# Graph attention with routed experts on one core: dummy products during the first loads, group 0 normalised ahead of the weight copies, and the routing seed moved

**Profile.** How to read it: one execution, slowest core, us unless ns; L and a number is a source line. 1 busy time by engine, 2 the same in 40 slices (tenths; PEclk the granted TensorE clock), 3 DMA queues, 4 the chain that set the end, 5 groups by cost and what they waited for, 6 DMA issues and landing times.

```text
span 455.6 us, 11418 instructions
## 1 busy us (share of the span) xinstructions
PE 372.8 (82%) x2965; PEld 347.3 (76%) x2966; DVE 259.4 (57%) x997; ACT 224.3 (49%) x564; POOL 259.4 (57%) x283
## 2 busy tenths in 40 slices
PE   2779879877866868952999999994399999999991
PEld 1558758656755757852999999994299999999991
DVE  2599999998787766730444444442044444444451
ACT  1358856575652644430545555552055555555540
POOL 5123124856872147777777666666037665776663
PEclk9999999999877876995999999998589999999996
DMA  3254325544654514946998877846667676676610
GB/s 99 81 162 133 113 81 147 180 141 151 194 189 165 152 37 151 274 172 206 312 297 280 261 257 257 274 169 202 173 192 223 213 237 216 209 232 219 227 35 0
DMA packets 75546, 83.34 MB, mean 183 GB/s; under 512 B 10564, under 2 KB 60111, under 8 KB 75504
## 3 DMA queue, kind: packets, MB, share of 16 engines
q1 hardware_dynamic: 66032, 61.58, 44.3%
q0 software_dynamic: 9472, 21.26, 13.3%
HBM read 36.06 MB, written 28.94 MB: 143 GB/s over the span
## 4 chain that ended last, share of the span: by engine, by line
PE 47%; DVE 18%; issue 13%; POOL 8%; DMA 5%; SPq 4%; ACT 3%; POOLq 0%; DVEq 0%; ACTq 0%
PE bank L487 23%; PE bank L497 11%; POOL out_dram L1027 6%; PE bank L364 5%; DVE h L678 3%; DVE stats L668 2%; DMA shared<-in_adj_dram 2%; ACT R L546 2%; DVE R L731 2%; PE bank L410 2%; PE bank L412 2%; POOL sorted_rows L1005 2%; SPq L296 1%; DVE shared L708 1%; PE bank L418 1%
## 5 line engine op out<-in xcount | busy, mean ns | idle before, releaser
L487 PE MATMUL bank<-xT,w_t 128*128 128x128 f32 x1280 | 173.8, 280 | 2.5 <-issue 1.0
L487 PEld LDWEIGHTS bank<-xT,w_t 128*128 128x128 f32 x1280 | 160.0, 197 | 3.7 <-issue 3.6
L927 DVE TENSOR_TENSOR prob<-em,bank 128x256 f32<-128x256 f32 x160 | 67.4, 421 | 134.1 <-ACT em L612 99.5
L612 ACT ACTIVATE em<-bank 128x256 f32<-128x256 f32 x160 | 61.3, 384 | 110.8 <-PE bank L487 106.3
L1027 POOL DMA_INDIRECT out_dram<-R x80 | 78.6, 982 | 54.5 <-issue 30.6
L497 PE MATMUL bank<-W,prob 128*128 x640 | 98.1, 277 | 2.4 <-DVE prob L927 1.3
L1027 POOL DMA_INDIRECT sorted_rows<-R x80 | 78.7, 984 | 31.6 <-issue 27.4
L497 PEld LDWEIGHTS bank<-W,prob 128*128 128x128 f32 x640 | 84.5, 193 | 3.0 <-issue 3.0
L996 POOL TENSOR_TENSOR rstd<-var_eps,half_neg 128x4 f32<-128x4 f32 x32 | 32.6, 1028 | 85.0 <-DVE var_eps L684 85.0
L1005 POOL DMA_INDIRECT sorted_rows<-R,ROW x64 | 64.7, 1012 | 18.4 <-issue 17.5
L364 PE MATMUL bank<-ident,R 128*128 128x128 f32 x224 | 37.9, 296 | 44.0 <-DMA R<-sorted_rows 25.5
(11 more groups left out here) (124 smaller groups left out, 371.5 us busy)
## 6 DMA issues: line engine op xcount, KB each, us to landing
R<-sorted_rows SPq DMA_DIRECT2D x160, 130.0 KB
w_t<-W SPq DMA_DIRECT2D x80, 256.0 KB, 2.4
W<-in_L_ffn_w_dram SPq DMA_DIRECT2D x48, 128.0 KB, 3.1
sorted_rows<-pad SPq DMA_DIRECT2D x34, 130.0 KB, 2.3
R<-in_x_dram SPq DMA_DIRECT2D x16, 256.0 KB, 3.0
shared<-in_adj_dram SPq DMA_DIRECT2D x16, 256.0 KB, 3.8
sorted_rows<-R POOLq DMA_INDIRECT x80
out_dram<-R POOLq DMA_INDIRECT x80
```

Source lines behind the costliest of these rows:

```text
L487: ins = nc.tensor.matmul(H[k][:, m * P:(m + 1) * P], w_t[:, par, k, m * P:(m + 1) * P], xT[:, par, k * P:(k + 1) * P], start=True, stop=True)
L612: nc.scalar.activation(sil[:, k % 2, :], H[k][:, 0:HC * P], ACT.Silu).then_inc(silu_ready, 1)
L927: V.tensor_tensor(hidT[:, k, :], sil[:, k % 2, :], H[k][:, HC * P:2 * HC * P], ALU.mult).then_inc(hid_ready, 1)
```

**Old kernel.**

- median of 3 runs: 456.99 us (456.24 to 458.05)
- profiled execution, its own time: 457.38 us
- span of the profile: 455.6 us
- busy, share of the span: PE 82%, PEld 76%, DVE 57%, POOL 57%, ACT 49%
- chain that ended last, by engine: PE 47%, DVE 18%, issue 13%, POOL 8%, DMA 5%, SyncE's queue 4%, ACT 3%

**Computes.**

```
Wh  = layernorm(x) @ W.T
e   = leaky_relu(Wh @ a1 [:, None] + Wh @ a2 [None, :], 0.2)
att = softmax(where(adj > 0, e, -9e15))
x   = x + att @ Wh
h   = layernorm(x)
p   = softmax(h @ gate_w + gate_b);  the two largest of 16, made to sum to 1
x   = x + sum over the two experts e of p_e * (silu(h @ w1[e]) * (h @ w2[e])) @ w3[e]
```

**Patch.** Four edits, all in the first iteration and ahead of it.

1. TensorE starts with 12 products that nothing reads (WARM = 12, bf16, 512 columns, a broadcast column of `ones_bf`) as soon as `ident` is made, while the small loads are on their way. They write to the bank RT.
2. The weight products go to the bank TH2 instead of TH, and ScalarE copies them, in the order `dst_w`, `src_w`, `WgT`; TensorE waits for all three (`setup_v` 4) only ahead of the first product that uses them.
3. VectorE, rid of the copies and of the wait for the seed, goes from `a12b` to normalising group 0.
4. The seed stands in TensorE's list behind all of group 0's products.

```
+    WARM = 12
...
-        r_seeded = sem("r_seeded")
...
         def _(pe):
             TH, TP, TH2, E, WH, HP, LO, RT = bank
+            pe.wait_ge(const_steps, 7)
+            for _ in range(WARM):
+                nc.tensor.matmul(RT[:], ones_bf[:], ones_bf[:, 0:1].broadcast_to([P, GG * N]), start=True, stop=True)
             pe.wait_ge(small_in, 80)
             pe.wait_ge(const_steps, 11)
             pe.wait_ge(setup_v, 1)
-            nc.tensor.transpose(TH[:, 0:P], Wg[:], ident[:])
-            nc.tensor.matmul(TH[:, P:2 * P], Wg[:], a12b[:, 0, :], start=True, stop=True)
-            nc.tensor.matmul(TH[:, 2 * P:3 * P], Wg[:], a12b[:, 1, :], start=True, stop=True).then_inc(setup_p, 1)
+            nc.tensor.transpose(TH2[:, 0:P], Wg[:], ident[:])
+            nc.tensor.matmul(TH2[:, P:2 * P], Wg[:], a12b[:, 0, :], start=True, stop=True)
+            nc.tensor.matmul(TH2[:, 2 * P:3 * P], Wg[:], a12b[:, 1, :], start=True, stop=True).then_inc(setup_p, 1)
             Z = RT[:, 0:BT * NL * NE].rearrange("p (t c e) -> p t c e", c=NL, e=NE)
-
-            nc.tensor.matmul(RT[:], ident[:], h2T[:], start=True, stop=True).then_inc(r_seeded, 1)
-            pe.wait_ge(setup_v, 4)
...
                 if has(0):
                     pe.wait_ge(hT_ready, i + 1)
+                    if i == 0:
+                        pe.wait_ge(setup_v, 4)
                     if later(i, 1):
                         pe.wait_ge(em_ready, i)
...
                         ins = nc.tensor.matmul(WH[:, g * D:(g + 1) * D], hT[:, par, g * N:(g + 1) * N], WgT[:],
                                                start=True, stop=True)
                     ins.then_inc(wh_done, 1)
+                if i == 0:
+                    nc.tensor.matmul(RT[:], ident[:], h2T[:], start=True, stop=True)
...
+            act.wait_ge(setup_p, 1)
+            for n, (dst, src) in enumerate(((dst_w, 2), (src_w, 1), (WgT, 0))):
+                nc.scalar.activation(dst[:], TH2[:, src * P:(src + 1) * P], ACT.Copy).then_inc(setup_v, 1)
             phases(iteration, choose, place, settle, lambda i: None)
...
             ins.then_inc(setup_v, 1)
-            dve.wait_ge(setup_p, 1)
-            V.tensor_copy(WgT[:], TH[:, 0:P]).then_inc(setup_v, 1)
-            V.tensor_copy(src_w[:], TH[:, P:2 * P]).then_inc(setup_v, 1)
-            V.tensor_copy(dst_w[:], TH[:, 2 * P:3 * P]).then_inc(setup_v, 1)
             dve.wait_ge(const_steps, 17)
-            dve.wait_ge(r_seeded, 1)
             phases(iteration, choose, place, settle, beside)
```

**Outcome.** The edit saved 1.0% of the run time.

| | before | after |
|---|---|---|
| median, 6 runs each | 458.27 us (456.24 to 459.02) | 453.44 us (451.32 to 454.71) |
| profiled execution, its own time | 457.38 us | 454.71 us |
| span of the profile | 455.6 us | 452.9 us |

The ratio of the two times is 0.990, 95% interval 0.987 to 0.993: 4.6 us of 458.3 less, clear of no change but under 2%, with 4.5 us forecast. A second set of runs of the changed kernel (E5) gave 0.9875, interval 0.983 to 0.992. Ratios compare the separate runs, without those over 1.5% above the fastest of their kernel, and differ by up to 0.003 from the quotients of the medians.

What follows compares the result with a forecast made beforehand. The prediction took an unbroken chain of waits from time 0 to bound the kernel. Group 0 gains 5.3 us, the seed leaves 5.1, group 2's load 4.5: 457.38 less 4.5 is 452.9, median 452.5, range 450.8 to 455.2 us.

Steps and rivals of the forecast that it cites:

- The sum: Whole kernel: 4.5 us of the start's gain carried through to the end, 457.38 to 452.9, median 452.5 us.
- the same distance where GpSimd's dispatches begin: Sign at GpSimd's last dispatches: the lead of 4 to 5 us seen near 26 us is still there.
- Dummies: TensorE's start: twelve products from about 3.15 us, clock rising during them, end near 7.5, weight products undelayed at 7.87.
- sign of dummies 0.22 us apart at the end: TensorE's start: the twelve products stand 0.42 us apart at first and 0.22 at the end.
- Copies on ScalarE: Ahead of ScalarE's hT copy: three weight copies at 0.40 us each, 8.6 to 9.8 us.
- Group 0, the seed: First groups: `em` of group 0 5.3 us sooner; the moved seed costs about 0.2, leaving 5.1 us.
- Loads: Group 2's adjacency load: a new VectorE wait of 0.1 to 1.3 us, median 0.6; 4.5 us carried on.
- the order on all queues is the old one: Rest of the kernel after the first groups: queue order unchanged, so 4.5 us is carried through.
- Rival, the clock rises too late: Group 0's products all at the low level: 0.8 us left, up to 2.4; 454.6 to 456.2 us; chance 0.13.
- Rival, the load sets it: Group 2's slow adjacency or slower ScalarE copies: carried gain 3.0 to 3.8, 453.2 to 454.0 us; chance 0.19.
- Rival, more falls of the clock later: Loop over groups: three more slow groups at 2.2 us each cost 6.6 us, making 459; chance 0.04.

Runs made afterwards that it cites:

- E5: Changed kernel once more, no edit, profiled and timed again; 452.13 us against 457.11, ratio 0.9875.
- E3: Changed kernel with the seed put back ahead of group 0's transposes on TensorE's list only; ratio 0.994.
- E4: Changed kernel with the three weight copies back on VectorE, ahead of group 0's normalisation; ratio 0.996.
- E6: Changed kernel with more dummy products in TensorE's waits inside the loop over groups; 450.19 us, ratio 0.984.
- E9: Changed kernel with 15 earlier start dummies (waiting for ones_bf alone) and dummies in the loop's waits, twelve ahead of group 14's transposes; 446.75 us, ratio 0.979.
- E10: E9 with twelve and ten more dummies ahead of the two resumptions of the expert part; 443.65 us, ratio 0.973.
- E1: Changed kernel without its twelve dummy products, all else as changed; 454.26 us, ratio 0.995.
- E8: Changed kernel with ones_bf filled first on GpSimd and 15 dummies that wait for that alone; ratio 0.990.

**Why the prediction was right, step by step.**

- **The sum.** 4.5 us were forecast; 4.6 and 5.7 (0.0125 of 457.1) were measured in the two sets. The total is right, but two errors met in it: the start gave more than 4.5 us, and the loop behind it gave some back, which I had set at nothing. At `em` of group 5 the two profiles were 6.1 and 6.4 us ahead of the kernel before, at the dispatches 3.5 and 5.2. So the mechanism of the start was right, but that the total came out within 0.1 us of the forecast in the first set is luck. The sign "the same distance where GpSimd's dispatches begin" failed in the first profile.
- **Dummies.** Mis-sized: I took a rise of the clock in their midst and an end near 7.5, at most 8.1. In the first profile all twelve ran at the low level and took 5.30 us. The weight products started at 8.18, 0.31 late, and the level rose only among them: they took 0.9 us, not 0.65. The sign of dummies 0.22 us apart at the end failed there. In E5, with the same twelve, the dummies took 4.61 us and the weight products 0.75, from 7.89. The point of the step, group 0 at the high level, held in each profile of a kernel with dummies.
- **Copies on ScalarE.** 0.40 us each were assumed, by the nearest rows; the first took 0.28, they follow each other at 0.17, and the three end at 9.71. With that the transposes, done at 9.66, and the copies release hT at the same time.
- **Group 0, the seed.** h at 7.83 (7.8 said), L412 at 10.34 (10.5), `em` at 12.40 (12.55), group 1's transposes at 14.17 (14.5). The seed runs 13.09 to 14.11, and the chain goes past it through h: it costs nothing instead of 0.2. E3 puts 0.8 us on its old place, E4 1.4 us on VectorE's copies.
- **Loads.** The new wait is there, at 14.92, but 0.21 us long and not 0.6: the adjacency issued at 11.62 landed in 3.3, the lower end. So 5.15 us and not 4.5 was carried past group 2: this term made the forecast of the start too small. Group 3's adjacency landed in 3.31, not 3.82 as in the earlier trace rows, which gave another half microsecond. Both are landing times of single loads. The load between the `em` of groups 5 and 6 went the other way: "the order on all queues is the old one" put it at nothing, and it took 3.92 us instead of 3.30, and 3.75 to 4.29 in the profiles of E5, E6, E9 and E10. Why it is longer stays open.
- **Rival, the clock rises too late.** E1 is this case made on purpose, though without the dummies' own cost: `em` at 14.45, the gain 2.3 us by its ratio (0.8 to 3.9). I had put it at 0.8 to 2.4; its lower half rested on a seed at the low level, which E1 didn't have. The case itself did not occur: L412 lasted 1.12 us in the changed kernel.
- **Rival, the load sets it.** As it was put, for group 2, it did not occur: the adjacency of groups 2 and 3 held VectorE up for 0.2 us each.
- **Rival, more falls of the clock later.** The mechanism is real: E9, which takes the falls away, gains 6.0 us at the dispatches over E5 (160.87 to 154.83). The price of 2.2 us a group was high: groups 8, 11 and 13 cost 1.5 to 1.7 us each, as only part of each group ran at the low level. Behind group 0, four groups have an L410 (L412 after) of 1.5 us or more in each of the three profiles: 7, 13, 14 and 15 before, 8, 11, 14 and 15 in the first after, 7, 11, 14 and 15 in E5. So the number did not differ, but what lay on the chain did: before, the chain passes group 7 through VectorE's routing work. Whether the change moves falls onto the chain on average, one profile of the kernel before can't tell; it stays open. It never came near the three more slow groups that would have made it slower.

The Trainium skill, page "TensorE: Matmul & The Clock Gate", Part 1, says that how many products are slow at a start differs between runs. These profiles agree: the same twelve dummies from the same start took 5.30, 4.61 and 4.22 us (first profile, E5, E6).

**What to carry to other kernels.**

Where TensorE waits for its first loads, products that nothing reads brought it to the high level by the first products of group 0, and they cost nothing as long as they end ahead of the load; past that each costs its own length. Where the first link of a pipeline waits for something that only a later step needs (the seed here), move it behind the first group, into a place where another engine is still at work. When a gain at the start has shrunk by the end, compare the two kernels group by group, and the granted clock and the loads where the lead falls. Filling the waits of the loop was worth about as much as the start, 0.9 to 1.1% (from 0.990 and 0.9875 to 0.979, E9) against 1.0 to 1.25%; with the two resumptions of the expert part it was 1.5 to 1.7% (0.973, E10).

**What the runs showed of the hardware.**

- The granted clock column showed 1.00 over the first 15 us of all profiles, while in the kernel before the same pair of products took 3.79 us for group 0 and 2.05 for group 1 (3.78 for group 0 in E1). Until the first recorded fall, durations tell the level.
- ScalarE's copies of 128x128 from PSUM took 0.28 us for one and 0.17 from one to the next, less than the 0.39 of an exponential of that size.
- After E8's dummies TensorE was idle for 1.27 us and still ran the next products at the high level (three weight products in 0.74 us, against 1.30 in the kernel before).
- In the first profile of the changed kernel the granted clock fell within the loop though no wait of TensorE that the profile shows between 50 and 150 us was longer than 2.6 us. With dummies in these waits (E9) no fall was recorded there.
